# The softmax reciprocal of an attention layer, refined on VectorE in PSUM instead of on GpSimd and VectorE in SBUF

## What was changed

The GpSimd multiply sum x r and ScalarE's copy of the sums go. ScalarE takes the logarithm straight from the sums' PSUM bank, and r is ready one score earlier. VectorE does two steps at the end of slot 1's scores: it writes -(sum x r) into the sums' bank, and reads it back to make (2 - sum x r) x r in `newton`. The bank is free for TensorE after the second of them (`newton_ready`), no longer after ScalarE's copy (`sum_copied`). GpSimd multiplies the copied values by `newton`. At the end of the program VectorE reads the values from their bank.

```diff
+RECIPROCAL_AT = (1, 1)
+REFINE_AT = (1, "sums")
...
-            def check_reciprocal(u):
-
-                pool.wait_ge(recip_ready, u + 1)
-                pool.tensor_tensor(newton[:, :], newton[:, :], recip[:, :], ALU.mult).then_inc(reciprocal_checked, 1)
-
             def normalise(u, g):
 
                 pool.wait_ge(newton_ready, u + 1)
-                pool.tensor_tensor(attn[:, g % 2, :], newton[:, :], recip[:, :], ALU.mult).then_inc(attn_scaled, 1)
+                pool.wait_ge(value_copied, u + 1)
+                pool.tensor_tensor(attn[:, g % 2, :], attn[:, g % 2, :], newton[:, :], ALU.mult).then_inc(attn_scaled, 1)
...
-                        wait(pool, sum_copied, u)
+                        wait(pool, log_done, u)
...
-                    wait(act, attn_scaled, stacked)
-                    act.copy(newton[:, :], bank_[:, :]).then_inc(sum_copied, 1)
+                    wait(act, newton_ready, stacked)
+                    act.activation(recip[:, :], bank_[:, :], ACT.Ln).then_inc(log_done, 1)
...
-            def correct(u, g):
-
-                dve.wait_ge(value_copied, u + 1)
+            def refine(u, sums_bank):
+
+                dve.wait_ge(recip_ready, u + 1)
+                dve.scalar_tensor_tensor(sums_bank[:, :], sums_bank[:, :], -1.0, recip[:, :],
+                                         ALU.mult, ALU.mult).then_inc(reciprocal_checked, 1)
                 dve.wait_ge(reciprocal_checked, u + 1)
-                dve.scalar_tensor_tensor(newton[:, :], newton[:, :], -2.0, attn[:, g % 2, :],
+                wait(dve, attn_scaled, u)
+                dve.scalar_tensor_tensor(newton[:, :], sums_bank[:, :], 2.0, recip[:, :],
                                          ALU.add, ALU.mult).then_inc(newton_ready, 1)
...
-                if not (first and g == 0):
-                    if s == (2 if last and g == 3 else 3):
-                        correct(u - 1, (g - 1) % 4)
...
+                            if (s, step) == REFINE_AT and u > 0:
+                                refine(u - 1, work_bank(b, g, 0, slot_items(b, g, 0)[-1][0]))
...
-            dve.tensor_tensor(newton[:, :], last_sum_bank[:, :], recip[:, :], ALU.mult).then_inc(reciprocal_checked, 1)
-            correct(u, G - 1)
+            refine(u, last_sum_bank)
             dve.wait_ge(newton_ready, u + 1)
-            dve.tensor_tensor(attn[:, (G - 1) % 2, :], newton[:, :], recip[:, :], ALU.mult).then_inc(last_scaled, 1)
+            dve.wait_ge(value_done, u * T + T)
+            dve.tensor_tensor(attn[:, (G - 1) % 2, :], value_bank[:, :], newton[:, :], ALU.mult).then_inc(last_scaled, 1)
...
                 if kind == "d":
-                    pe.wait_ge(sum_copied, b * G + items[k - 2][0])
+                    pe.wait_ge(newton_ready, b * G + items[k - 2][0])
```

More of the change, by code:

```diff
@@ L82 @@
 MASKED_LATER = [[()] * 4] * 8
-CHECK_AT = 2
+RECIPROCAL_AT = (1, 1)
+REFINE_AT = (1, "sums")
 VECTOR_ADDS = (3,)
@@ L288, in build_kernel @@
         add_done, vector_add_done, later_masked = map(sem, ["add_done", "vector_add_done", "later_masked"])
-        sum_copied, log_done, recip_ready = map(sem, ["sum_copied", "log_done", "recip_ready"])
+        log_done, recip_ready = map(sem, ["log_done", "recip_ready"])
         reciprocal_checked, newton_ready = map(sem, ["reciprocal_checked", "newton_ready"])
@@ L561, in _ @@
                     for s in range(1, 4):
-                        if s == CHECK_AT and not (first and g == 0):
-                            check_reciprocal(u - 1)
                         if not (last and g == 3):
@@ L657, in copy_values @@
                 wait(act, attn_ready, u - 1)
[L658 to L663, removed]
+                act.copy(attn[:, g % 2, :], value_bank[:, :]).then_inc(value_copied, 1)
             def first_reciprocal(u):
@@ L706, in _ @@
                                     item(b, g, 0, *sums_item)
-                                if (s, what) == (1, 1) and not (first and g == 0):
-                                    sums_log(u - 1)
-                                if (s, what) == (1, 2) and not (first and g == 0):
+                                if (s, what) == RECIPROCAL_AT and not (first and g == 0):
                                     first_reciprocal(u - 1)
@@ L722, in _ @@
             act.activation(recip[:, :], recip[:, :], ACT.Exp, scale=-1.0).then_inc(recip_ready, 1)
-            copy_values(u, G - 1)
             act.wait_ge(last_scaled, 1)
@@ L910, in _ @@
                                 aside(b, g, s, first, last)
+                            if (s, step) == REFINE_AT and u > 0:
+                                refine(u - 1, work_bank(b, g, 0, slot_items(b, g, 0)[-1][0]))
             u = B * G - 1
-            dve.wait_ge(recip_ready, u + 1)
-            dve.tensor_tensor(newton[:, :], last_sum_bank[:, :], recip[:, :], ALU.mult).then_inc(reciprocal_checked, 1)
-            correct(u, G - 1)
+            refine(u, last_sum_bank)
             dve.wait_ge(newton_ready, u + 1)
-            dve.tensor_tensor(attn[:, (G - 1) % 2, :], newton[:, :], recip[:, :], ALU.mult).then_inc(last_scaled, 1)
+            dve.wait_ge(value_done, u * T + T)
+            dve.tensor_tensor(attn[:, (G - 1) % 2, :], value_bank[:, :], newton[:, :], ALU.mult).then_inc(last_scaled, 1)
             hi, lo = attn_parts(B - 1)
@@ L1050, in sums @@
                 mm.then_inc(work_full, 1)
-            emptied = {"v": v_ready, "w": v_ready, "b": mask_k_ready, "o": out_ready, "d": sum_copied}
+            emptied = {"v": v_ready, "w": v_ready, "b": mask_k_ready, "o": out_ready}
             def wait_bank(b, k):
```

## The computation

```python
h = jnp.maximum(_layernorm(x, axis=-1), 0.0)          # x: (16, 512, 512) f32
q = heads(h @ Wq + bq)                                # 16 heads of 32
k = heads(h @ Wk + bk)
v = heads(h @ Wv + bv)
scores = jnp.einsum('bhqd,bhkd->bhqk', q, k) * scale
scores = jnp.where(adj[:, None] == 0, -jnp.inf, scores)
attn = jax.nn.softmax(scores, axis=-1)
out = jnp.einsum('bhqk,bhkd->bhqd', attn, v)
x = x + out.transpose(0, 2, 1, 3).reshape(b, s, 512) @ Wo + bo
```

## Where the time went without the edit

| what | value |
|---|---|
| three runs, slowest core | 275.31, 273.55, 274.76 us; median 274.76 |
| profiled execution, core 6 (its slowest), first to last instruction | 272.7 us |
| the other seven cores in it | 267.8 to 272.3 us |
| TensorE matmul busy | 249.3 us (91%) |
| VectorE, GpSimd, ScalarE busy | 171.0 (63%), 152.0 (56%), 130.8 us (48%) |
| the `newton` step on VectorE (L808), 8 times | 17.2 us, mean 2.15, median 0.75 us |
| TensorE waiting for a maximum of VectorE | 3.9 us, once |

### One profiled run, no edit

How to read it: one execution, slowest core, us unless ns; L and a number is a source line. 1 busy time by engine, 2 the same in 40 slices (tenths; PEclk the granted TensorE clock), 3 DMA queues, 4 the chain that set the end, 5 groups by cost and what they waited for, 6 DMA issues and landing times.

```text
span 272.7 us, 3872 instructions; the slowest of 8 cores (267.8 to 272.7 us)
## 1 busy us (share of the span) xinstructions
PE 249.3 (91%) x1250; PEld 148.3 (54%) x1268; DVE 171.0 (63%) x359; ACT 130.8 (48%) x228; POOL 152.0 (56%) x118
## 2 busy tenths in 40 slices
PE   7499599999899999984899999999999799998995
PEld 7488487664356565532466555565545266522563
DVE  3672959367697877679647145734697977353144
ACT  1444250345446655562364648444853434387630
POOL 5446651036825980897059834885399539875200
PEclk9659989999999999999599999999999999999999
DMA  6859997003700671180005400378117201110004
GB/s 152 269 140 324 260 214 222 5 0 70 164 2 0 157 185 51 30 201 4 0 0 134 104 0 0 71 163 266 43 45 165 65 1 38 44 38 0 2 0 154
DMA packets 16676, 25.82 MB, mean 95 GB/s; under 512 B 3984, under 2 KB 4240, under 8 KB 16656
## 3 DMA queue, kind: packets, MB, share of 16 engines
q1 hardware_dynamic: 16592, 25.56, 35.4%
q10 hardware_dynamic: 64, 0.02, 0.0%
HBM read 10.75 MB, written 2.10 MB: 47 GB/s over the span
## 4 chain that ended last, share of the span: by engine, by line
PE 58%; DVE 13%; SPq 12%; issue 6%; DMA 5%; ACT 3%; POOL 1%; DVEq 0%; ACTq 0%
PE work L937 19%; PE score L1015 9%; PE max L991 8%; PE value L1039 7%; PE score L1014 6%; SPq L390 6%; DVE max L775 5%; DMA res<-in_adj_dram 3%; DVE mask_q L765 3%; SPq L408 3%; DVE newton L808 2%; PE work L1048 2%; SPq L372 2%; DVE top L775 1%; ACT probs L651 1%
## 5 line engine op out<-in xcount | busy, mean ns | idle before, releaser
L775 DVE CUSTOM_DVE_ANT_0 max<-max,mask_q 128x512 f32<-128x512 f32 x128 | 87.1, 709 | 49.7 <-PE max L991 35.3
L651 ACT ACTIVATE probs<-score 128x512 f32<-128x512 f32 x128 | 74.7, 598 | 56.7 <-PE score L1015 51.8
L1015 PE MATMUL score<-stacks 98*128 98x512 f32 x128 | 73.8, 591 | 0.3 <-DMA stacks<-top_lo 0.3
L524 POOL TENSOR_TENSOR prob_sum<-prob_sum,probs 128x512 f32<-128x512 f32 x49 | 63.1, 1318 | 5.5 <-ACT probs L651 5.4
L517 POOL TENSOR_TENSOR prob_sum<-probs 128x512 f32<-128x512 f32 x28 | 36.3, 1318 | 48.9 <-ACT probs L651 24.8
L991 PE MATMUL max<-stacks 96*128 96x512 f32 x128 | 50.9, 414 | 4.1 <-DVE top L775 3.9
L1014 PE MATMUL score<-mask_k,identb 128*128 128x512 bf16 x110 | 43.4, 394 | 3.1 <-ACT probs L651 1.7
L1014 PEld LDWEIGHTS score<-mask_k,identb 128*128 128x128 bf16 x128 | 12.5, 98 | 45.0 <-issue 32.2
L991 PEld LDWEIGHTS max<-stacks 96*128 96x128 f32 x128 | 24.3, 193 | 19.1 <-DVE top L775 14.0
L1039 PE MATMUL value<-probs,v_sb 128*32 128x512 f32 x256 | 34.3, 608 | 0.0
L1015 PEld LDWEIGHTS score<-stacks 98*128 98x128 f32 x128 | 26.0, 203 | 0.1
(11 more groups left out here) (142 smaller groups left out, 393.9 us busy)
## 6 DMA issues: line engine op xcount, KB each, us to landing
stacks<-parts SPq DMA_DIRECT2D x84, 128.0 KB, 2.3
x_sb<-in_x_dram SPq DMA_DIRECT2D x12, 256.0 KB, 4.2
stacks<-attn_hi SPq DMA_DIRECT2D x12, 128.0 KB, 2.3
probs<-in_L_gnn_Wq_dram SPq DMA_DIRECT2D x2, 512.0 KB, 8.1
probs<-in_L_gnn_Wk_dram SPq DMA_DIRECT2D x1, 1024.0 KB, 11.9
prob_sum<-in_L_gnn_Wv_dram SPq DMA_DIRECT2D x1, 1024.0 KB, 11.0
res<-in_adj_dram SPq DMA_DIRECT2D x4, 256.0 KB, 7.9
probs<-in_L_gnn_Wo_dram SPq DMA_DIRECT2D x1, 1024.0 KB, 11.6
```

Of the source, the lines that this page charges most:

```text
L524: pool.tensor_tensor(prob_sum[:, j, :], prob_sum[:, j, :], probs[:, s % 2, j, :], ALU.add).then_inc(add_done, 1)
L651: act.activation(probs[:, s % 2, j, :], score_bank[j % 2][:, :], ACT.Exp, scale=SCALE).then_inc(exp_done, 1)
L775: dve.tensor_tensor_reduce(scores[:, :], scores[:, :], mask_q[:, t, :], 1.0, NEG_MAX, ALU.add, ALU.max, top[:, j * T + t:j * T + t + 1]).t ...
L1015: pe.matmul(to[:, :], k_stack[0:3 * DH + 2, slot, j, s * P:(s + 1) * P], q_stack[0:3 * DH + 2, slot, j, :], start=(j in MASKED_LATER[u][s] ...
```

## Expected

TensorE, nearly always busy, was taken to bound the kernel: 274.8 - 1 (wait) - 1.7 (clock) + 2.4 (new bank wait in group 3) = 274.5 us, no change that matters; range 271.2 to 278.0 us.

## Timing with the edit

Slower: a run takes 1.6% more time than it did.

The changed kernel takes 280.14 us (median of 4 runs, 278.08 to 280.52), the kernel before in the same comparison 275.03 us (4 runs, 273.55 to 277.69). The ratio is 1.0156, 95% interval 1.011 to 1.020: slower by 3.0 to 5.5 us.

What follows compares the result with a forecast made beforehand.

Steps and rivals of the forecast that it cites:

- What bounds the kernel: Eight head groups: TensorE is nearly always busy, so only what reaches it counts.
- The new wait for the bank in group 3: Batch 0, group 3: transposes could start at 144.32, bank free near 146.8; a new TensorE wait of 2.4 us.
- The same wait in group 1: Batch 0, group 1: a like shift, mostly swallowed by the later mask wait, counted only through the halved gain.
- The gain at the mask conversion: Batch 0, group 2: half of the wait and clock dip won, about 1 us of wait and 1.7 us of clock.
- the conversion needs a pause of GpSimd: Batch 0, group 2: conversion seems to need GpSimd's pause, so it starts somewhere between 122 and 128.5 us.
- the forecast's own other branch: Batch 0, group 2: the mask conversion slips in early, wait and clock dip both vanish; time near 272.3 us.
- The end of the program: Program end: the chain keeps its three VectorE steps and TensorE is busy throughout, so no change.
- The two refinement steps themselves: After slot 1's maxima, in the sums' bank: two added VectorE steps of about 0.75 us.

## Looking back

### Why the prediction was wrong

The forecast was 274.5 us, no change, within 271.2 to 278.0; the changed kernel took 280.14 us against 275.03. The main cause: VectorE writes and reads the refinement in the sums' PSUM bank at the end of slot 1, and TensorE, which wants that bank for its next work item, waits 2.32 us for it in groups 1 and 3 of batch 0; each wait is followed by a stretch at half clock that costs 1.7 us more. By the trace 4.1 us are lost up to the end of group 1 and 4.4 us between slot 1 and the end of group 3. With the same two steps put two maxima earlier in the slot, so that the bank is free when TensorE asks, the kernel took 268.61 us, 2.6% faster than the kernel before: it is the lateness of the steps, not their work.

Point by point (us counted from each core's first exponential, changed kernel against the kernel before):

- **What bounds the kernel.** TensorE, busy 91% of the span before and after; only what reached it counted. Right: the three other engines were busy for 3.4 to 9.2 us less each, and the time rose.
- **The new wait for the bank in group 3, put at 2.4 us.** The wait was there and measured 2.32 us; its price, 4.4 us, was mis-sized, because the low clock behind it was left out. With the two waits filled by nine products each, the bank held as long, the two stretches of low clock vanished and the program was 3.1 us shorter.
- **The same wait in group 1, put at nothing, as swallowed by TensorE's later wait for a maximum behind the mask conversion.** (In the mask conversion VectorE turns four tiles of the next batch's mask from int32 into bf16.) This step failed. It cost 4.1 us, and nothing swallowed it: with the refinement placed earlier TensorE came to that place as early as in the kernel before and still did not wait, and the gain there was the same (6.7 us, and 6.8 in the changed kernel), so lateness won nothing. This and the next point are the largest misses.
- **The gain at the mask conversion, put at 2.7 us (1 us of wait and 1.7 us of clock).** It was 6.8 us, between the end of group 2 and slot 1 of group 3: the wait of 3.90 us shrank to 0.27, and the low clock behind it, which cost at most 3.4 us, vanished. The forecast took it that the conversion needs a pause of GpSimd. In the changed kernel it did not: GpSimd had no pause, and the two engines took turns, 5.21 us for the four tiles. In the kernel before with its `newton` step alone moved away from the conversion, the conversion did wait for the pause, 7.52 us, and only 2.7 us were won. So the forecast's own other branch, in which wait and dip both vanish, is what happened here; it put the time near 272.3 us, because it too left out the low clock behind the new waits and the small waits.
- **Small waits, not counted.** The same lateness also cost TensorE 0.9 us at a maximum in groups 2 and 5 and 0.7 us at the bank in groups 4 and 6, 3.1 us together; none of them is left with the refinement placed earlier. Of the 2.2 us of them that fall in batch 1, 1.6 us came back there, most of it because TensorE no longer waited for the DMA of the maxima's rows (1.39 us on the slowest core).
- **The end of the program, no change.** It holds: the last group and the tail together moved the difference from 4.0 to 3.4 us, and the tail behind the last exponential moved it by 0.1.

So the sum was not -2.7 + 2.4 = -0.3 but, by the trace, 4.1 (to the end of group 1) + 1.1 (group 2) - 6.8 (to slot 1 of group 3) + 4.4 (the rest of group 3) + 0.9 + 1.2 - 0.9 - 0.6 (groups 4, 5, 6, then 7 with the tail) = 3.4 us. Two misses cancelled, which was luck: 4.1 us of cost not counted in group 1, and 4.1 us of gain not counted at the mask conversion. What is left of the error, 3.7 us, is 2.0 in group 3, most of it the low clock behind the wait, and 1.1 in group 2 and 0.6 in batch 1, from small waits. The median rose by 5.1 us; the interval of the ratio, 3.0 to 5.5 us, holds 3.4; what lies ahead of the first exponential scatters from run to run, and no more than that is claimed for the rest.

The two refinement steps themselves behaved as estimated: 0.69 to 0.73 us each, with one input in PSUM and one in SBUF, also where GpSimd was adding at the same time, while the old step with both in SBUF took up to 6.79 us beside GpSimd. By the Trainium skill, page "SBUF — State Buffer", section "Who interferes with whom", a VectorE instruction with two SBUF inputs contends with a GpSimd one that reads SBUF, and one with at most one SBUF input, outside the two-port modes, does not; these durations agree.

### What to carry to other kernels

When a PSUM bank becomes scratch space, ask which engine is next in that bank and when it asks for it, at every place of the program, and put the steps before that moment; moving them ahead of two maxima turned +1.6% into -2.6% here. Price a new idle stretch of a busy TensorE with the clock behind it: 2.32 us of waiting cost 4.1 us. And do not let a later wait "swallow" a new one before it is clear that the change leaves the later wait standing.

### What the runs showed of the hardware

- A VectorE step with both inputs in SBUF can wait through several GpSimd instructions, not one: 6.79 us, through some four additions of 1.24 us and a subtraction of 1.33 us, until GpSimd paused. By the same section of the Trainium skill's page "SBUF — State Buffer", issue order decides who blocks, for a whole instruction; the trace differs in that the wait lasts over about five.
- The outcome isn't fixed. In the kernel before with only two transposes moved to a later slot, this step took 6.76 to 6.78 us on seven cores; on the eighth it took 0.67 us, GpSimd's seven additions 11.07 instead of 8.71 us, and the core was over 7 us ahead of the others. On all eight cores this step and a GpSimd addition started within 0.04 us of each other. In the kernel before three such steps of each core started 1.05 to 1.12 us into an addition; they took 0.71 to 0.79 us, and GpSimd's next addition took about 1.74 us instead of 1.28.
- A third outcome is taking turns: four tiles of the mask conversion took 5.21 us in all, while GpSimd's instructions beside them grew from 1.28 to 1.47 us.
- Idle time of 2.32 us in a dense stretch of TensorE was followed by part of a stretch at 1.2 GHz at both places on all eight cores; nine products of 0.24 us each in its place kept the clock at 2.4 GHz. Waits of 0.7 and 1.4 us close together were followed by the low clock on two cores of eight, so the length of one wait alone does not tell.
